# Attention scores of each head from 32 rows of their own, in a frame of 32 equal steps per batch

**Profiler page.** How to read it: one execution, slowest core, us unless ns; L and a number is a source line. 1 busy time by engine, 2 the same in 40 slices (tenths; PEclk the granted TensorE clock), 3 DMA queues, 4 the chain that set the end, 5 groups by cost and what they waited for, 6 DMA issues and landing times.

```text
span 821.4 us, 11706 instructions
## 1 busy us (share of the span) xinstructions
PE 740.3 (90%) x3862; PEld 428.5 (52%) x3862; DVE 544.7 (66%) x1301; ACT 428.8 (52%) x816; POOL 150.4 (18%) x182
## 2 busy tenths in 40 slices
PE   3899999999999998999899989998999998768992
PEld 2645346534653465346534653465346535657872
DVE  6688567956795679567956795689478831633442
ACT  1016662666266627652765277537753875424451
POOL 2401100310041004100310031013001200543443
PEclk9959999999999999999999999999999999989997
DMA  3570210131012102310131023101310105576770
GB/s 104 175 184 14 93 33 20 55 110 30 16 66 103 28 14 66 105 34 8 66 104 35 6 66 105 38 3 53 105 38 4 55 13 204 156 262 205 238 264 8
DMA packets 33948, 67.45 MB, mean 82 GB/s; under 512 B 5325, under 2 KB 13518, under 8 KB 32864
## 3 DMA queue, kind: packets, MB, share of 16 engines
q1 hardware_dynamic: 28560, 51.47, 19.7%
q0 software_dynamic: 5328, 15.24, 5.8%
HBM read 42.54 MB, written 24.54 MB: 82 GB/s over the span
## 4 chain that ended last, share of the span: by engine, by line
PE 61%; DVE 15%; issue 10%; DMA 6%; ACT 5%; POOL 1%; SPq 1%; POOLq 0%; DVEq 0%; ACTq 0%
PE ps L543 14%; PE ps L507 12%; PE ps L533 11%; DVE mx L1244 6%; PE ps L452 5%; DMA prob<-rows_dram 3%; ACT prob L853 2%; PE ps L768 2%; PE ps L462 2%; DVE row L1297 2%; PE ps L446 2%; PE ps L555 1%; PE ps L430 1%; DMA rows_dram<-row,slot 1%; PE ps L434 1%
## 5 line engine op out<-in xcount | busy, mean ns | idle before, releaser
L1244 DVE TENSOR_REDUCE mx<-ps 128x1 f32<-128x512 f32 x512 | 331.3, 684 | 104.8 <-PE ps L507 103.3
L853 ACT ACTIVATE prob<-ps 128x512 f32<-128x512 f32 x512 | 280.2, 596 | 121.7 <-PE ps L533 117.4
L533 PE MATMUL ps<-q_st,k_one 104*128 104x512 f32 x512 | 222.6, 469 | 17.2 <-ACT prob L853 17.1
L507 PE MATMUL ps<-k_one,q_st 96*128 96x512 f32 x512 | 219.4, 449 | 1.6 <-DVE mx L1244 1.0
L533 PEld LDWEIGHTS ps<-q_st,k_one 104*128 104x128 f32 x512 | 91.9, 188 | 117.2 <-ACT prob L853 84.7
L507 PEld LDWEIGHTS ps<-k_one,q_st 96*128 96x128 f32 x512 | 96.9, 194 | 100.3 <-DVE mx L1244 74.6
L543 PE MATMUL ps<-prob,v_sb 128*32 128x512 f32 x1024 | 135.8, 604 | 2.1 <-ACT yraw L860 1.0
L1056 POOL TENSOR_TENSOR f_rs<-f_ve,neg_half 128x4 f32<-128x4 f32 x8 | 8.1, 1015 | 357.1 <-DVE f_ve L1289 357.1
L1102 POOL DMA_INDIRECT out_dram<-prob,out_no x46 | 45.5, 990 | 58.1 <-DVE prob L1509 40.5
L452 PE MATMUL ps<-xnT_hl,wc_hl 128*128 128x512 f32 x192 | 52.6, 400 | 0.0
L755 PE MATMUL ps<-prob 128*128 128x256 f32 x184 | 45.9, 394 | 3.9 <-DMA prob<-w_exp_dram 3.2
(11 more groups left out here) (205 smaller groups left out, 765.1 us busy)
## 6 DMA issues: line engine op xcount, KB each, us to landing
prob<-w_exp_dram SPq DMA_DIRECT2D x23, 512.0 KB, 5.0
prob<-rows_dram SPq DMA_DIRECT2D x18, 513.0 KB, 4.5
qk_dram<-qk_hl SPq DMA_DIRECT2D x8, 1024.0 KB, 3.9
q_st<-qk_dram SPq DMA_DIRECT2D x48, 128.0 KB
k_one<-qk_dram SPq DMA_DIRECT2D x192, 32.0 KB
rows_dram<-pad POOLq DMA_DIRECT2D x9, 513.0 KB, 14.7
qk_hl<-rows_dram SPq DMA_DIRECT2D x5, 513.0 KB, 3.7
x_tok<-x_dram SPq DMA_DIRECT2D x8, 256.0 KB, 3.1
```

The lines of the kernel that those rows point to most:

```text
L507: mm(ps[:, m_bank(b, i), :], q_st[0:C_ROW, head // HG, t * P:(t + 1) * P], k_one[0:C_ROW, head, :], start=True, stop=True).then_inc(S["m_d ...
L533: mm(ps[:, e_bank(n, last), :], k_one[0:C_END, g * HG + k // NT, mt * P:(mt + 1) * P], q_st[0:C_END, g, :], start=True, stop=True).then_in ...
L853: A(prob[:, (g % 2) * HG + k // NT, k % NT, :], ps[:, e_bank(n, last), :], ACT.Exp, scale=SCALE).then_inc(S["exp_done"], 1)
L1244: V.tensor_reduce(mx[:, head // HG, t, head % HG:head % HG + 1], ps[:, m_bank(b, i), :], AX.X, ALU.max).then_inc(S["max_done"], 1)
```

**Old kernel.**

| what | value |
|---|---|
| median of 3 runs | 822.8 us (819.31 to 823.96) |
| profiled execution | 823.22 us, span 821.4 us |
| TensorE busy | 740.3 us (90%) |
| VectorE busy | 544.7 us (66%) |
| ScalarE busy | 428.8 us (52%) |
| GpSimd busy | 150.4 us (18%) |
| TensorE's share of the chain that ended last | 61% |

**Computes.**

```python
xn = _layernorm(x)                        # x: 8 batches x 512 tokens x 128
s  = attn_ref(xn, ...)                    # gated convolution branch, a small MLP, out_w
g  = silu(ffn_ref(xn, ...))               # attention with 16 heads of 8 channels, then 8 experts
out = x + s * g

# inside ffn_ref
qkv  = (layernorm(x) @ w_qkv)             # q, k, v: 16 heads, DK = 8
attn = softmax(einsum('bhnd,bhmd->bhnm', q, k) / sqrt(DK))
y    = einsum('bhnm,bhmd->bhnd', attn, v)
x    = x + y @ w_proj
logits = layernorm(x) @ gate_w + gate_b
out  = expert[argmax(logits)](...)        # x + second layer of gelu(first layer)
```

**Change tried.** The score stacks are laid out anew: each of the four heads of a group has 32 rows of its own (three parts of 8 rows, then two rows for the negated maximum), in q as in k, so that a maximum product reads 24 rows and an exponent product 26. The heads of a group alternate from product to product. The k stacks with zeros and the copies that filled them go; the stacks, `hm`, `xn1T` and `xn` become two or three buffers.

The schedule of a batch becomes a frame of 32 steps. Each has two exponent products, two maximum products that are 36 tiles ahead, and at most a few items of other work, which comes from batches f-1 to f+2. The normalisation of x goes from VectorE to GpSimd, the high parts of q and k from VectorE to ScalarE. At some steps `keep_busy` issues products of constants whose results nothing reads.

```diff
+HEAD_ROWS = 32
+STACK = 3 * DK
+STACK_C = STACK + 2
+BUSY = (2, 3, 3, 4)
+        def m_head(i):
+            return i // (HG * NT), i // HG % NT, (i + 2) % HG
...
-                        mm(ps[:, m_bank(b, i), :], q_st[0:C_ROW, head // HG, t * P:(t + 1) * P], k_one[0:C_ROW, head, :],
-                           start=True, stop=True).then_inc(S["m_done"], 1)
+                    if at > 2:
+                        pe.wait_ge(S["max_done"], at - 2)
+                    rows = slice(HEAD_ROWS * j, HEAD_ROWS * j + STACK)
+                    mm(ps[:, at % 3, :], q_st[b % 2][rows, g, t * P:(t + 1) * P], k_st[b % 2][rows, g, :],
+                       start=True, stop=True).then_inc(S["m_done"], 1)
...
-                    mm(ps[:, e_bank(n, last), :], k_one[0:C_END, g * HG + k // NT, mt * P:(mt + 1) * P],
-                       q_st[0:C_END, g, :], start=True, stop=True).then_inc(S["e_done"], 1)
+                    g, mt, j = n // (HG * NT), n // HG % NT, n % HG
+                    rows = slice(HEAD_ROWS * j, HEAD_ROWS * j + STACK_C)
+                    mm(ps[:, e_bank(b, n), :], k_st[b % 2][rows, g, mt * P:(mt + 1) * P], q_st[b % 2][rows, g, :],
+                       start=True, stop=True).then_inc(S["e_done"], 1)
...
+                def keep_busy(bank, count):
+                    for _ in range(count):
+                        mm(ps[:, bank, :], wc_hl[:, 0, 0, 0:P], wc_hl[:, 0, 0:2, :].rearrange("p j c -> p (j c)"),
+                           start=True, stop=True, skip_group_check=True)
...
+                for f in range(NB):
+                    for k in range(STEPS):
+                        for n in (2 * k, 2 * k + 1):
+                            e_tile(f, n)
+                        for at in range(N_ST * f + LEAD + 2 * k, N_ST * f + LEAD + 2 * k + 2):
+                            if at < N_ST * NB:
+                                m_tile(at)
+                        between(f, k)
+                        if f == NB - 1:
+                            last_between(k)
...
+                def p_xn(b):
+                    wide = lambda a: a.rearrange("p (t o) -> p t o", o=1).to_broadcast([P, NT, D])
+                    G.tensor_tensor(xn[b % 3][:], x_tok[:], wide(x_mv[:, :, 0]), ALU.subtract)\
+                        .then_inc(S["x_centred"], 1)
+                    G.tensor_tensor(xn[b % 3][:], xn[b % 3][:], wide(x_rs[:]), ALU.mult).then_inc(S["xn_part"], 1)
+                    G.tensor_tensor(xn1[:], xn[b % 3][:], wide(x_r1[:]), ALU.mult).then_inc(S["xn_ready"], 1)
```

More of the change, by code:

```diff
@@ L147, in fused_block @@
         u = sb("u", [P, NC, L])
-        hm = sb("hm", [P, NC, L])
+        hm = [sb(f"hm_{i}", [P, NC, L]) for i in range(2)]
         sq = th
@@ L277, in loads_of, with e_bank, gate_bank, conv_bank @@
             return 16 * (i // BUFS) + 16
[L279 to L304, removed]
+        def m_head(i):
+            return i // (HG * NT), i // HG % NT, (i + 2) % HG
+        def e_bank(b, n):
+            if b == NB - 1 and n >= N_ST // 2:
+                return (3, 4, 0, 1, 2)[(n - N_ST // 2) % 5]
+            return 3 + n % 2
+        def gate_bank(b, c):
+            return 6 + c if b == 0 else 6
+        def conv_bank(b, c):
+            return 3 + c if b == 0 else 6
+        def c_bank(b, g):
+            return 7 if (b, g) == (0, 0) else 6 if g == 3 else 5
+        def y_bank(b, g):
+            return 6 if g == 2 or (b, g) == (NB - 1, NG - 1) else 7
+        def yT_bank(b, g):
+            return 6 if g == 2 else 7
+        def f_bank(b, bank):
+            return 3 if b == NB - 1 else bank
         with nc.Block() as block:
@@ L309, in _, with load_x, spill_qk @@
             def _(sp):
-                def load_x(b, first):
-                    if not first:
-                        sp.wait_ge(S["xn_ready"], b)
+                def load_x(b):
+                    if b > 0:
+                        sp.wait_ge(S["xn_part"], b)
                     sp.dma_start(x_tok[:], x_v[b]).then_inc(S["x_loaded"], 16)
-                def spill_qk(b, first):
+                def spill_qk(b):
                     sp.wait_ge(S["qk_split"], 2 * b + 2)
+                    if b > 0:
+                        for half in range(2):
+                            sp.wait_ge(stacked[half], STACKED * b)
@@ L317, in spill_qk, with stack_qk @@
                     sp.dma_start(qk_dram, qk_hl[:].bitcast(F32)).then_inc(S["qk_spilled"], 16)
-                def stack_qk(b, half, copies):
+                def stack_qk(b, half):
                     groups = slice(half * NG // 2, (half + 1) * NG // 2)
[L322 to L332, removed]
+                    if half == 0:
+                        sp.wait_ge(S["qk_spilled"], 16 * b + 16)
+                        if b > 1:
+                            sp.wait_ge(S["e_done"], N_ST * (b - 1))
+                    for copy in range(3):
+                        for stack, piece in zip((q_st[b % 2], k_st[b % 2]), ((0, 2), (1, 2), (0, 3))[copy]):
+                            src = qk_dram[:, piece, :].rearrange("(g r) n -> r g n", g=NG)
+                            for j in range(HG):
+                                row = HEAD_ROWS * j + DK * copy
+                                sp.dma_start(stack[row:row + DK, groups, :].bitcast(F32),
+                                             src[DK * j:DK * j + DK, groups, :]).then_inc(stacked[half], 16)
@@ L342, in _ @@
                 sp.dma_start(main_sb[:], main_pack).then_inc(S["main_loaded"], 16)
[L343 to L373, removed]
@@ L375, in _, with frame @@
-                batches(sp, body)
+                load_x(1)
+                spill_qk(0)
+                sp.wait_ge(S["k_ones_set"], 2)
+                stack_qk(0, 0)
+                stack_qk(0, 1)
+                load_x(2)
+                place_c(0, 0)
+                def frame(f):
+                    if f + 1 < NB:
+                        spill_qk(f + 1)
+                    place_c(f, 1)
+                    if f + 1 < NB:
+                        stack_qk(f + 1, 0)
+                    if f + 3 < NB:
+                        load_x(f + 3)
+                    if f + 1 < NB:
+                        stack_qk(f + 1, 1)
+                    place_c(f, 2)
+                    place_c(f, 3)
+                    if f > 0:
+                        sp.wait_ge(S["scattered"], 64 * f)
+                    sp.dma_start(x_row, x_v[f]).then_inc(S["xrow_loaded"], 16)
+                    if f + 1 < NB:
+                        place_c(f + 1, 0)
@@ L378, in load_tile @@
+                for f in range(NB):
+                    frame(f)
                 def load_tile(i):
@@ new lines, in pv @@
+                def pv(b, g, mts):
+                    if mts[0] == 0:
+                        pe.wait_ge(S["exp_done"], N_ST * b + HG * NT * (g + 1))
+                        pe.wait_ge(S["v_ready"], b + 1)
+                        if g == 0:
+                            if b > 0:
+                                pe.wait_ge(S["yTs_ready"], b)
+                            else:
+                                pe.wait_ge(S["rbc_ready"], 1)
+                        if g == 1:
+                            pe.wait_ge(S["zr_ready"], b + 1)
+                        if g == 2:
+                            if b + 1 < NB:
+                                pe.wait_ge(S["h_var_ready"], b + 2)
+                            else:
+                                pe.wait_ge(S["crow_ready"], NG * b + NG)
+                        if g == 3 and b + 1 < NB:
+                            pe.wait_ge(S["rbc_ready"], b + 2)
+                        if g == 3 and b + 1 == NB:
+                            pe.wait_ge(S["ynorm_ready"], NG * b + 3)
+                    for mt in mts:
+                        for j in range(HG):
+                            last = mm(ps[32 * j:32 * j + 32, y_bank(b, g), :], v_sb[:, mt, g * HG + j, :],
+                                      prob[:, (g % 2) * HG + j, mt, :], start=(mt == 0), stop=(mt == NT - 1),
+                                      skip_group_check=True)
+                    if mts[-1] == NT - 1:
@@ L587, in r_ranks @@
                     pe.wait_ge(S["hot_ready"], b + 1)
+                    bank = f_bank(b, 5)
                     for t in range(NT):
@@ L616, in _ @@
                 for c in range(NC):
-                    last = mm(ps[:, 5, 0:D], cproj_sb[:, c, :], outT_sb[:, c, :], start=(c == 0), stop=(c == NC - 1))
+                    last = mm(ps[:, 3, 0:D], cproj_sb[:, c, :], outT_sb[:, c, :], start=(c == 0), stop=(c == NC - 1))
                 last.then_inc(S["setup_pe"], 1)
@@ L739, in _, with scores @@
-                batches(pe, body)
+                for c in range(NC):
+                    a_gate(0, c)
+                for c in range(NC):
+                    a_taps(0, c, range(TAPS))
+                def scores(begin, end):
+                    for at in range(begin, end):
+                        m_tile(at)
+                scores(0, 4)
```

(276 more changed lines are left out.)

798 lines of the change are left out of this document (309 added, 489 removed).

**Effect.** Change in run time: -7.1%.

| | before | after |
|---|---|---|
| median | 821.4 us (819.31 to 823.96, 4 runs) | 763.2 us (758.99 to 767.58, 4 runs) |
| ratio, 95% interval | | 0.929 (0.923 to 0.9351) |
| profiled span | 821.4 us | 757.2 us |
| first exponent product | 65.8 us | 84.9 us |
| start of the last exponent product | 681.6 us | 627.2 us |

The kernel is faster by 7%: 58 us less, where 151 were forecast. The two spans differ by 64.2 us: the stretch from the first to the last exponent product shrinks from 615.8 to 542.3 us (-73.5), the start grows by 19.1 us, the tail shrinks by 9.8 us.

The account below looks back on a forecast made before the run. VectorE was to set the pace at 55.3 us, plus 4 us allowed: 59 to 60 us a frame in place of 80. Seven frames save 143 us, the last 8: 822.8 - 143 - 8, about 672 us, range 645 to 715.

Parts of the forecast that it names:

- 151 were forecast: Whole kernel: seven frames save about 143 us and the last frame 8 us, taking 822.8 to about 672 us.
- the tail: End of the kernel: the expert tail of 120 us stays as before.
- products whose rows lie in different groups run beside one another: TensorE, each step: two exponent and two maximum products use four different row groups and may overlap; without overlap nothing shortens.
- allowed only for pairs: TensorE, middle frame: if only pairs of score products overlap, the scores fall to about 27 us.
- the load of the other engines: Middle frame: VectorE falls from 58.7 to 55.3 us by losing scalings and casts; ScalarE stays at about 47 us.
- 21.8 us: TensorE, middle batch: work other than score products, taken as 76.3 us busy less 54.5 us of score products.
- 2 for filler: TensorE, middle frame: about 2 us of filler, within a TensorE total of 50 us.
- the 4 us that the forecast allowed for waits: Middle frame: allowance for steps with extra products or bank waits, on top of VectorE's 55.3 us, giving 59 to 60.
- the start was taken to stay as it was: Ahead of the first frame: the start takes as long as before.
- The strongest way to a slower kernel: TensorE: no row-group overlap and half the clock, 153 us a frame at worst, about 1,330 us; chance of slower 0.03.

**Why the prediction was wrong in size and right in direction.**

The measured outcome is 763 us, 7% less than before. It is less because the score products run up to four at a time: counted from the end of one product to the end of the next, they take 18.4 us of TensorE's time in a middle frame, where they took 36.0 us in 80 us of the kernel before. It is no more than 7% because TensorE's other work, 40.3 us before and 45.0 us after, stays in the same queue and sets the pace: with 2.1 us of constant products and 3.5 us idle, a frame takes 69 us.

- Right: products whose rows lie in different groups run beside one another. Four score products of 512 columns took 0.44 us together; with the order changed so that all four read the same 32 rows they took 1.13 us, 2.6 times as long, and the kernel took 952.5 us. The forecast had allowed only for pairs. The Trainium skill, "TensorE: Matmul & The Clock Gate", in "Measured speedup vs the span model", gives 3.07 times for four row groups at 32 rows and 512 columns; the 2.6 measured here agrees roughly.
- Right: the load of the other engines. VectorE has 56.06 us in a frame of 69 (55.3 was forecast) and ScalarE 46.45 (47).
- Wrong, and the step that failed: the forecast took the score products' busy time, 54.5 us, from TensorE's 76.3 us in an 80 us window of the kernel before and sized all its other work by the difference, 21.8 us. The busy times of neighbouring products lie over one another, so one cannot be subtracted from the whole. The trace of the kernel before shows it:

```profile
352.10 0.40 PE L507 MATMUL ps<-k_one,q_st 96*128 96x512 f32 x1
352.34 0.40 PE L533 MATMUL ps<-q_st,k_one 104*128 104x512 f32 x1
352.58 0.40 PE L507 MATMUL ps<-k_one,q_st 96*128 96x512 f32 x1
352.82 0.39 PE L533 MATMUL ps<-q_st,k_one 104*128 104x512 f32 x1
```

A score product is recorded as busy for 0.40 us, but the next starts after 0.24. Counted from end to end, so that nothing is counted twice, the scores took 36.0 of the 76.3 us and the rest 40.3, nearly twice the 21.8 that were forecast. (The busy times of the other groups, added up, come to 47 us; with 54.5 that is 101.7 us in a window of 80, so both sums count time twice.) In the changed frame the forecast had 27 us for scores, 21.8 for the rest and 2 for filler, about 50 in all. TensorE measured 18.4, 45.0 and 2.1, or 65.5 us, and 3.5 idle; VectorE's 56 us never came to set the pace. The scores gained more than was forecast, and this was luck: the pairs were a cautious guess. With the right split and the same guess TensorE would have come to about 60 us (18 + 40.3 + 2) and, with the 4 us that the forecast allowed for waits, the frame to about 64 in place of 59 to 60. So the subtraction is about half of what a frame of 69 us missed; the other half is near the 4.7 us by which the rest grew, from 40.3 to 45.0 us, and why it grew was not isolated.

- Shown by changing that work alone: with half of the products of probabilities and v left out the kernel took 724 us, 39 us less, where TensorE was relieved of 59 by estimate; with these products done twice it took 844 us, 80.5 us more, where 119 were added. About two thirds pass to the time in either direction. The other third is put down to hand-overs and the clock, which was not isolated further: a step that TensorE leaves sooner meets the exponential before it (0.596 us each), and a step that is longer hides a copy.
- Rival, smaller than the profile's chain of waits had it: SyncE's copies. With the third group's maxima copied ahead of the next batch's second 24 stack copies the kernel took 750.4 us, 13 us less, where the chain gave SyncE and the copy of the maxima 11% of the span, about 80 us.
- Wrong: the start was taken to stay as it was. The first exponent product came 19.1 us later, at 84.9 us. The first maximum product started at 50.3 us in place of 36.8: SyncE waited 12.1 us for q and k to be written out (3.5 us before), and 24 copies fill the first half of the stacks where 15 did. From 44 to about 100 us the granted clock was 0.50, that is 1.2 GHz; in the kernel before it was 0.50 from 44 to 59 us only. With 60 constant products put into the wait ahead of it the first exponent product came no sooner (85.8 us) and the kernel took 771.4 us, so the part of the clock in it is not settled.
- The strongest way to a slower kernel, half the clock throughout, did not come about: from 105 to 600 us the clock was 0.98. Without the constant products the mean clock of the compared runs was 0.879 to 0.896 in place of 0.913 to 0.933, and the kernel was about 1% slower (2.7% by the median of all six executions).

In the sum: between the first and the last exponent product 151 us were to be saved, and 73.5 were. That accounts for 78 us of the miss, and the start for 19, less the 10 us by which the tail was shorter; why it was shorter was not looked into. The other 4 of the 91 us are those by which the profiled execution was faster than the median.

**What to carry to other kernels.**

On an engine whose records overlap, do not subtract the busy time of one group from the whole, nor add up the groups: read the timeline and count each product from the end of the one before. If the groups add up to more than the window, the subtraction is void. Small products in different row groups cost little beside one another (four in 0.44 us here), but only if the order in the queue alternates the groups; what then bounded this kernel was the rest of that queue. A line that is long in the chain of waits was worth about the idle time that ended with it here: 13 us, where the chain gave it about 80.

**What the runs showed of the hardware.**

- Four products of 24 to 26 rows and 512 columns in four row groups start within 0.02 us of each other, and the next product starts 0.44 us after the first. In one row group four take 1.13 us, 0.28 us each in the mean. Fewer rows alone made no product shorter: two of 26 rows take 0.57 us, as two of 104 rows did in the kernel before.
- With 14 us of constant products ahead of the first frame the granted clock was 1.00 to 54 us; among blocks of four products with waits between them it was 0.66 from 54 to 59 us, 1.00 to 64, 0.55 to 69 and 0.50 from 69 to 84 us.
